# Two biased cross-attentions with 77 keys, rebuilt on 32-row and 32-column tiles of TensorE

## What was changed

Keys, queries and values take another layout. Queries of all four batches are projected first and kept. The keys are stored with four heads of a group of 32 rows side by side (`Kz`), so that a tile's scores are four products of 32 rows each, all 16 heads at once. The values are masked to 32 columns per group of four heads (`Vm`), a matrix of ones of the same shape gives the sums (`Sm`), and both write 32-column quarters of one bank, already transposed, so the transposes of the output are gone and the division acts on 128 x 128 elements. The first half of a tile goes through eight exponentials, one per head with the negated maximum as bias; the second half is subtracted by GpSimd and exponentiated in one. VectorE subtracts nothing. Bias and mask have four buffers, the transposed probabilities four, padded to 640 columns. The hardware loops are written out.

```diff
-                    ins_ = pe.matmul(bank(2 * (u % 2) + j)[:, 0:4 * KC], qT_s[:, t * P:t * P + P],
-                                     Kbd[:, ds(b, 1), h:h + 4, :].rearrange("p a h k -> p (a h) k"),
+                for g in range(4):
+                    at = slice(32 * g, 32 * g + 32)
+                    ins_ = pe.matmul(bank(g)[:, 0:4 * KC], qT_s[at, n * P:n * P + P], Kz_s[at, b, :],
+                                     start=True, stop=True)
...
-                for c, n in enumerate(rows_of):
-                    ins_ = pe.matmul(bank(6)[:, 0:72], pT_s[0:n, u % 2, c * P:c * P + P],
-                                     Vbd[0:n, ds(b, 1), u % 2, c, :, :].rearrange("p a h e -> p (a h) e"),
-                                     start=(c == 0), stop=(c == NCH - 1))
+                for sums in range(2):
+                    for r in range(3):
+                        for g in range(4):
+                            half, a = divmod(g, 2)
+                            c = 2 * a + r
+                            ins_ = pe.matmul(bank(6)[32 * g:32 * g + 32, sums * P:sums * P + P],
+                                             Sm[:, a, r, :] if sums else Vm[:, b, g, r, :],
+                                             pT_s[:, 2 * (n % 2) + half, c * P:c * P + P], start=(r == 0), stop=(r == 2))
...
+            queries(0)
+            queries(1)
+            scores(0)
+            queries(2)
+            queries(3)
+            for n in range(1, NT + 3):
+                if n < NT:
+                    scores(n)
+                if n <= NT:
+                    turn_probs(n - 1, 0)
+                if n >= 6 and n % T == 2:
+                    project((n - 6) // T)
+                if 2 <= n <= NT + 1:
+                    av(n - 2)
+                if n <= NT:
+                    turn_probs(n - 1, 1)
...
+            def probs_by_head(n):
+                u = 2 * n
+                act.wait_ge(s_max, first + u + 1)
+                for h in range(HH):
+                    head = sc_s[:, u % 4, h * KC:h * KC + KC]
+                    ins_ = act.activation(head, head, ACT.Exp, bias=nm_s[:, u % 4, h:h + 1])
+                ins_.then_inc(s_probs, 1)
...
+            def copy_pT(n, half):
+                act.wait_ge(s_turned, first + 2 * n + half + 1)
+                if n >= 2:
+                    act.wait_ge(s_av, use * NT + n - 1)
+                act.copy(pT_s[:, 2 * (n % 2) + half, :], bank(4, 2)[:, 0:NCH * P]).then_inc(s_pT, 1)
...
+            for n in range(NT + 1):
+                if n < NT:
+                    probs_by_head(n)
+                if n >= 1:
+                    copy_pT(n - 1, 1)
+                if n < NT:
+                    probs(n)
+                    copy_pT(n, 0)
...
+            def divide(n):
+                dve.wait_ge(s_av, use * NT + n + 1)
+                t = n % T
+                step(dve.reciprocal(sw["rec"], bank(6)[:, P:2 * P]))
+                dve.tensor_tensor(oT_s[:, t * P:t * P + P], bank(6)[:, 0:P], sw["rec"], ALU.mult).then_inc(s_oT, 1)
...
+            for n in range(NT + 3):
+                if n < NT:
+                    add_bias(n, 0)
+                    add_bias(n, 1)
+                    max_of(n, 0)
+                    max_of(n, 1)
+                if n in (1, 2, 3):
+                    values(n)
+                if 2 <= n <= NT + 1:
+                    divide(n - 2)
+                if n >= 6 and n % T == 2:
+                    residual((n - 6) // T) if use else add_input((n - 6) // T)
...
+            for n in range(NT):
+                subtract_max(n)
+                if use == 1 and n + 2 < NT:
+                    mask(n + 2)
```

More of the change, by code:

```diff
@@ L388, in flamingo_kernel @@
[L388 to L394, removed]
@@ L395, in flamingo_kernel @@
-        U = 2 * T
+        bias_s = sw["bias"].rearrange("p (n h k) -> p n h k", n=4, h=H)
+        mask_s = sw["mask"].rearrange("p (n k) -> p n k", n=4)
+        maskf = sw["maskf"].rearrange("p (n k) -> p n k", n=4)
+        sc_s = sw["sc"].rearrange("p (n k) -> p n k", n=4)
+        nm_s = sw["nm"].rearrange("p (n h) -> p n h", n=4)
+        pT_s = sw["pT"].rearrange("p (n k) -> p n k", n=4)
+        oT_s = sw["oT"]
+        x1 = sw["x1"].rearrange("p (t d) -> p t d", t=T)
+        o_s = sw["o"].rearrange("p (n d) -> p n d", n=T)
@@ L433, in kv_pool, with values_bias @@
             pool.memset(vs[:, :, NCH - 1, :], 0.0).then_inc(vs_zero, 1)
[L434 to L443, removed]
+            for a in range(2):
+                ins_ = pool.tensor_copy(Sm[:, a].rearrange("p r (j e) -> p r j e", e=DK),
+                                        head_of_key[:, 2 * a:2 * a + 3, 4 * a:4 * a + 4].unsqueeze(3)
+                                        .to_broadcast([P, 3, 4, DK]))
+            ins_.then_inc(ones_set, 1)
+        def values_bias(pool, use, b):
+            pool.wait_ge(kv_out, use * B + b + 1)
+            pool.tensor_tensor(vs[:, b], vs[:, b], row(SMALL[use] + "_bv").unsqueeze(1).to_broadcast([P, NCH, D]),
+                               ALU.add).then_inc(kv_bias, 1)
         def kv_tensor(pe, use, done):
@@ L478, in kv_scalar @@
                 act.copy(vs[:, b, 0:4, :], bank(a + 1).rearrange("p (c d) -> p c d", c=4)).then_inc(kv_out, 1)
[L480 to L515, removed]
         def load_matrices(sp, i):
@@ L524, in attend_sync @@
             sp.wait_ge(turn_done, done)
[L526 to L551, removed]
-        def attend_pool(pool, step, use, done):
[L554 to L559, removed]
-                pool.wait_ge(bias_in[t % 2].sem, bias_in[t % 2].at(g, 16 * (t // 2 + 1)))
-                pool.tensor_tensor(bias_s[:, t % 2], bias_s[:, t % 2],
-                                   maskf[:, t % 2].unsqueeze(1).to_broadcast([P, H, KC]), ALU.add)\
-                    .then_inc(masked.sem, 1)
-            def power(b):
-                pool.wait_ge(f_var.sem, f_var.at(b, 0))
-                pool.tensor_tensor(rstd[:, 0:T], varr[:, 0:T], expo[:, 0:T], ALU.pow).then_inc(f_rstd.sem, 1)
[L569 to L573, removed]
-                    if by_pool(use, u):
-                        pool.wait_ge(s_max.sem, s_max.at(g, u + 1))
-                        subtract_max(pool, g, u)
-                    if use == 1 and u % 2 == 0 and u // 2 + 1 < T:
-                        mask(b, g, u // 2 + 1)
-                    if use == 0 and u == 6 and not first:
-                        power(b)
-            per = T if use == 1 else 0
-            if use == 1:
-                values_bias(pool, use)
-            turn(0, True)
-            with step.loop(B - 1, per, 1) as b:
-                turn(b, False)
@@ new lines, in attend_sync @@
+            for n in range(NT):
+                if n >= 4:
+                    sp.wait_ge(s_added, use * 2 * NT + 2 * (n - 4) + 2)
+                sp.dma_start(bias_s[:, n % 4:n % 4 + 1], ins["bias"][n:n + 1].rearrange("a p (h k) -> p a h k", h=H))\
+                    .then_inc(bias_in[n % 4], 16)
+                if use == 1:
+                    if n >= 4:
+                        sp.wait_ge(s_maskf, n - 3)
+                    sp.dma_start(mask_s[:, n % 4:n % 4 + 1].bitcast(I32), ins["mask"][n:n + 1].rearrange("a p k -> p a k"))\
+                        .then_inc(mask_in[n % 4], 16)
+                if use == 0 and 3 < n < 3 + len(MAT_PARTS):
+                    load_matrices(sp, n - 3)
@@ new lines, in attend_pool, with keys, mask, subtract_max @@
+        def attend_pool(pool, step, use, done):
+            first = use * 2 * NT
+            def keys(b):
+                pool.wait_ge(kv_out, use * B + b + 1)
+                pool.tensor_tensor(Kz_s[:, b].rearrange("p (j k) -> p j k", j=4),
+                                   kT_s[:, b:b + 1, :].to_broadcast([P, 4, KC]),
+                                   head_in_group[:, :].unsqueeze(2).to_broadcast([P, 4, KC]), ALU.mult).then_inc(s_keys, 1)
+            def mask(n):
+                pool.wait_ge(mask_in[n % 4], 16 * (n // 4 + 1))
+                pool.tensor_scalar(maskf[:, n % 4], mask_s[:, n % 4].bitcast(I32), 0, MASKED, ALU.is_equal, ALU.mult)\
+                    .then_inc(s_maskf, 1)
+                pool.wait_ge(bias_in[n % 4], use * 64 + 16 * (n // 4 + 1))
+                pool.wait_ge(s_maskf, n + 1)
+                pool.tensor_tensor(bias_s[:, n % 4], bias_s[:, n % 4], maskf[:, n % 4].unsqueeze(1).to_broadcast([P, H, KC]),
+                                   ALU.add).then_inc(s_masked, 1)
+            def subtract_max(n):
+                u = 2 * n + 1
+                pool.wait_ge(s_max, first + u + 1)
+                heads = sc_s[:, u % 4, 0:HK].rearrange("p (h k) -> p h k", h=HH)
+                pool.tensor_tensor(heads, heads, nm_s[:, u % 4].unsqueeze(2).to_broadcast([P, HH, KC]), ALU.add)\
+                    .then_inc(s_shift, 1)
+            def power(b):
+                pool.wait_ge(f_var, b + 1)
+                pool.tensor_tensor(rstd[:, 0:T], varr[:, 0:T], expo[:, 0:T], ALU.pow).then_inc(f_rstd, 1)
```

(173 more changed lines are left out.)

223 lines of the change are left out of this document (30 added, 193 removed).

## The computation

```python
q = split_heads(x_n @ Wq + bq)                 # (4, 16, 512, 8)
k = split_heads(ctx @ Wk + bk)                 # (4, 16, 77, 8)
v = split_heads(ctx @ Wv + bv)
s = einsum('bhqd,bhkd->bhqk', q, k) * 8 ** -0.5 + bias     # bias (4, 16, 512, 77)
s = where(mask == 0, MASKED, s)                # layer 2 alone
o = merge_heads(softmax(s) @ v) @ Wo + bo
```

## Where the time went without the edit

| | us |
|---|---|
| median of three executions | 2102.15 |
| the profiled execution, its span | 2102.93, 2101.2 |
| first biased attention: first scores on the chain, last row scaling of its layer norm | 23.38 to 145.81 |
| second: first piece of its chain on GpSimd, last projection on the chain | 1239.07 to 1399.98 |
| TensorE busy from 47 to 100 us, granted clock | 49.73 of 53.00, 0.97 |
| TensorE busy from 1290 to 1330 us, granted clock | 32.70 of 40.00, 0.94 |
| TensorE busy from 1235 to 1260 us, granted clock | 12.10 of 25.00, 0.66 |
| GpSimd busy from 1330 to 1370 us | 21.75 of 40.00 |

### Its profile

One profiled execution on the slowest core, in us unless ns is written; L12 is line 12 of the kernel. 1 busy time (PEld: TensorE's weight loads), 2 busy tenths in 40 slices (PEclk: granted clock), 3 DMA queues, 4 the chain that ended last, 5 costly groups with the idle time before them and its releaser, 6 DMA issues.

```text
span 2101.2 us, 33278 instructions
## 1 busy us (share of the span) xinstructions
PE 1806.6 (86%) x12050; PEld 1270.8 (60%) x12050; DVE 1112.7 (53%) x2849; ACT 888.6 (42%) x1951; POOL 478.5 (23%) x601
## 2 busy tenths in 40 slices
PE   6976175999999999997888957869999996979998
PEld 5754044577677776784456745656666654257776
DVE  7746765565564664663776658763333333142223
ACT  3434321465564563663764433322222221633433
POOL 3441101143242341443224345520000003000000
PEclk9978555999999999999999979969999998979999
DMA  6300000000000000000000012210000000000000
GB/s 245 97 24 0 0 1 0 1 2 2 1 2 1 1 2 1 2 2 1 1 1 1 1 39 76 78 43 1 31 15 15 29 1 0 1 21 21 20 20 20
DMA packets 11349, 43.00 MB, mean 20 GB/s; under 512 B 3424, under 2 KB 3552, under 8 KB 10720
## 3 DMA queue, kind: packets, MB, share of 16 engines
q1 hardware_dynamic: 11232, 41.44, 5.8%
HBM read 40.39 MB, written 1.05 MB: 20 GB/s over the span
## 4 chain that ended last, share of the span: by engine, by line
PE 71%; DVE 11%; issue 9%; POOL 6%; ACT 2%; DMA 0%; DVEq 0%; POOLq 0%; SPq 0%; ACTq 0%
PE psum L2302 11%; PE psum L1439 7%; PE psum L1393 7%; PE psum L1400 6%; PE psum L2283 5%; PE psum L2285 5%; PE psum L2290 5%; PE psum L1367 3%; DVE xn L238 2%; POOL work L561 1%; PE psum L622 1%; PE psum L1407 1%; PE psum L1448 1%; PE psum L1373 1%; POOL rstd L282 1%
## 5 line engine op out<-in xcount | busy, mean ns | idle before, releaser
L1344 POOL TENSOR_SCALAR work<-work 128x589 f32<-128x589 f32 x256 | 191.3, 761 | 390.5 <-DVE work L1549 390.5
L2302 PEld LDWEIGHTS psum<-work 128*128 128x128 f32 x2048 | 237.5, 192 | 26.8 <-issue 26.8
L1544 DVE TENSOR_SCALAR_CACHE_REDUCE work<-psum 128x589 f32<-128x589 f32 x256 | 190.9, 766 | 111.7 <-PE psum L1393 111.7
L2302 PE MATMUL psum<-work 128*128 128x128 f32 x2048 | 237.7, 275 | 0.0
L1493 ACT ACTIVATE work<-work 128x589 f32<-128x589 f32 x256 | 200.3, 790 | 50.7 <-DVE work L1544 50.3
L2331 ACT ACTIVATE work<-psum 128x512 f32<-128x512 f32 x128 | 76.4, 597 | 247.0 <-PE psum L2285 247.0
L1393 PE MATMUL psum<-work 64*128 64x384 f32 (+1 forms) x1024 | 161.9, 434 | 3.4 <-DVE work L1544 3.4
L2397 DVE TENSOR_TENSOR work<-work,psum 128x512 f32<-128x512 f32 x128 | 88.0, 688 | 133.5 <-ACT work L2331 133.2
L1439 PE MATMUL psum<-work 128*64 128x128 f32 (+1 forms) x2560 | 154.2, 275 | 0.7 <-DVE work L1555 0.4
L1439 PEld LDWEIGHTS psum<-work 128*64 128x64 f32 (+1 forms) x2560 | 138.8, 136 | 17.5 <-issue 16.1
L1501 ACT COPY work<-psum 128x512 f32<-128x512 f32 x192 | 100.1, 595 | 96.4 <-PE psum L1400 96.4
(11 more groups left out here) (367 smaller groups left out, 3103.0 us busy)
## 6 DMA issues: line engine op xcount, KB each, us to landing
work<-in_bias_dram SPq DMA_DIRECT2D x32, 616.0 KB, 3.8
work<-in_experts_dram SPq DMA_DIRECT2D x8, 768.0 KB, 4.3
work<-in_experts_dram SPq DMA_DIRECT2D x8, 514.0 KB, 3.6
mats<-in_mats_dram SPq DMA_DIRECT2D x1, 2560.0 KB, 12.7
mats<-in_mats_dram SPq DMA_DIRECT2D x1, 2048.0 KB, 17.2
rows<-in_rows_dram SPq DMA_DIRECT2D x1, 1160.0 KB, 7.9
x<-in_x_dram SPq DMA_DIRECT2D x1, 1024.0 KB, 5.9
out_dram<-x SPq DMA_DIRECT2D x4, 256.0 KB, 2.4
```

Source lines behind the costliest of these rows:

```text
L1344: pool.tensor_scalar(probs, probs, rec_a[:, d % T, j:j + 1], 1.0, ALU.mult, ALU.mult)\
L1544: dve.tensor_scalar(pr_a[:, d % T, j, :], psum[:, scores_at(j)], -1.0, None, ALU.mult, ALU.min, accum_out=nm_a[:, d % T, j:j + 1]).then_in ...
L2302: ins_ = pe.matmul(bank(4 + i % 2)[:, t * P:t * P + P], h_m[:, i % 2, f, t * P:t * P + P], wts[:, e, off + f * P:off + f * P + P], start=( ...
```

## A guess before measuring

It took TensorE to bound the first attention and a chain through GpSimd's mask addition the second; at 5.3 and 5.0 us a tile they give back 25 and about 55 us, forecast 2024 us, range 1995 to 2062.

## Measured

Run time went down by 3.3%.

The kernel after takes 2030.81 us (median of four), the kernel before 2102.66 us in the same comparison: ratio 0.9666, 95% interval 0.9647 to 0.9684, 72 us less. The profiled execution spans 2028.7 us, 72.5 less than that of before.

| | before | after |
|---|---|---|
| first attention, us | 121.1 (24.72 to 145.81) | 100.1 (27.19 to 127.29) |
| second attention, us | 150.5 (1253.29 to 1403.75) | 102.0 (1229.14 to 1331.09) |
| from the second's layer norm on GpSimd to its first bias addition | 23.8 (from 1229.50) | 18.0 (from 1211.18) |

The account below looks back on a forecast made before the run.

Parts of the forecast that it names:

- start and tail: Both attentions, outside the steady tiles: about 13 us each, beside 5.3 us a tile in the first and 5.0 in the second.
- this collision: Second attention before: GpSimd's mask addition takes 2.79 us, with VectorE's half subtractions held to 3.14 us beside it.
- small tiles of the array overlap: TensorE, both attentions: scores 0.6 us, values and sums 1.4 to 2.8, so 4 to 5.4 us a tile instead of 7.
- losing case: TensorE's clock falls to half, 32-wide groups don't overlap, a tile costs 11 us, kernel 2130 us; chance of slower 0.04.
- The division: VectorE, each tile: a wider division, estimated at 0.65 us, within about 5 us of work.
- no partner left to collide with: GpSimd, second attention: 1.22 + 0.58 + 2.79 us of work, and nothing to collide with.
- eight short exponentials: ScalarE, each tile: estimated at 0.25 us each, within 4.2 us of work plus waits.

## Review

### Why the prediction was right, and what in it was not

The prediction gave 2024 us, in a range of 1995 to 2062, with 25 us from the first attention and 55 from the second; the kernel takes 2030.8 us, with 21.0 us from the first attention, 48.5 from the second and 5.8 from the second's earlier start. The direction and the split between the attentions were right. The prediction counted the second attention from GpSimd's first piece; from there to the last residual it took 164.7 us and takes 110.3, 54.3 less. That this meets the 55 is in part luck. It expected 5.3 us a tile in the first attention and 5.0 in the second, with about 13 us each for start and tail, and its sum does not come out by one reading: 16 tiles give the 25 with 13 us for start and tail together, the 55 only with 26, and 25 and 55 off 2102 leave 2022, not 2024. Measured, the second attention takes 5.72 us a tile, 11.5 us more in all than forecast, and 18.8 us are left for start and tail, 7 less than the 26.

The main cause of the outcome, and the largest that a run shows alone, about 30 of the 72 us: in the second attention VectorE's subtraction of the maxima no longer stands behind GpSimd's mask addition. In the kernel before it took 0.80 to 0.98 us free and up to 3.15 beside a mask addition, and the division and, at a change of batch, the next queries stood behind it. Taken off VectorE alone, in the kernel before, by exponentiating one half head by head, that attention fell from 150.5 to 121.0 us and the kernel by 30 us, while the first attention kept its 120 to 121. The prediction named this collision and its 3.14 us. What it did not see is that the new order removes it too: with the subtraction put back on VectorE in the kernel after, it took 0.87 us and cost 4.5 us in that attention.

The Trainium skill, on its page "SBUF — State Buffer", section "SBUF: two separate sides", says that of a VectorE operation with two SBUF inputs and a GpSimd operation that reads SBUF, the one that starts first gets a shared port pair for its whole instruction and the other one is blocked. The trace agrees: the mask addition that started first took its 2.57 us, and the subtraction that started 0.07 us later took 3.15 against 0.98 us.

The remaining gain, about 20 us in each attention, is where a step failed. The prediction had TensorE fall from 7 to between 4 and 5.4 us a tile because small tiles of the array overlap, and the pace follow. TensorE did fall, from 6.4 us busy a tile to 4.3 in the first attention and 4.1 in the second, and the products did overlap: 0.80 us for all scores of a tile (estimated at 0.6), 1.52 for values and sums (estimated at 1.4 to 2.8). But the scores' part of it bought no time. With the scores over all 128 rows again, 2.24 us a tile (each score then a sum over four heads), the kernel took 2031.85 us, by its ratio to the kernel before (0.9631 against 0.9666) no longer than with 32. TensorE was then busy 5.03 us a tile in the first attention, still below the 5.40 that a tile took, with a granted clock of 1.00 instead of 0.88. So the lower clock, which the prediction held for its losing case, took back about half of the 1.44 us, and the rest became idle time of TensorE. With the scores on 32 rows alone, in the kernel before, it took 2132.55 us, 1.1% more than the kernel before, its granted clock at 0.53 in the first batch.

The overlap of the columns is worth more. With the scores on 128 rows and the sums issued in series, so that values and sums take 2.24 us a tile and not 1.52, TensorE is busy 99% of a window of the first attention and sets the pace at 5.78 us a tile: the kernel took 2046.23 us, 7.7 and 4.0 us more in the two attentions than with overlapping sums, about 10 us by the ratio above the kernel after. The products of the values still overlap there. No run put them in series; if they cost as much as the sums did, 0.72 us a tile, it would by estimate be 11.5 us more in an attention where TensorE sets the pace.

So how much of those 20 us is overlap stays open. What the traces show is that TensorE carries less and stands idle less. For eight tiles of the first attention it was busy 51.0 of 54.7 us before; with overlap in scores and sums taken back it is busy 45.7 of 46.2. Gone from the window are the queries (2.0 us), the transposes of the output (1.2) and part of the values, and most of the 3.7 us of gaps. The queries projected in their turn again, and evacuated by VectorE, cost 5.5 us in the first attention and none in the second, some 9 us by the ratio. The other parts (the output that comes out transposed, the deeper buffers, the loops written out) were not tried one by one; what each of them gives is not shown.

Two smaller terms were off. The division was put at 0.65 us a tile and takes 1.24 (0.95 the reciprocal, 0.29 the product). And GpSimd was said to have no partner left to collide with: the residual of a batch (128x512, both inputs in SBUF) is one, 2.70 and 2.08 us in two of the four batches instead of 0.75. The timeline of VectorE in the kernel after:

```profile
1268.90 2.70 DVE L700 SCALAR_TENSOR_TENSOR x<-work,tg,x 128x512 f32<-128x512 f32 x1
1271.52 1.49 DVE L677 TENSOR_TENSOR work<-psum,work 128x616 f32<-128x616 f32 x2
```

The bias addition of the next tile follows it at once. These 3.3 us are a part of why the second attention runs at 5.72 us a tile over its 15 whole steps (1229.14 to 1314.99 us) where 5.0 was predicted; the first runs at 5.43 over its 15 (27.19 to 108.61 us), where 5.3 was predicted. The eight short exponentials, put at 0.25 us each, take 2.10 us together, as estimated.

### What to carry to other kernels

Before an engine's work is made shorter, ask from the trace whether its clock will stay: TensorE's shorter scores came with a lower granted clock, and longer ones at full clock kept the same pace. Look for instructions whose duration has two values, as 0.98 and 3.15 us here; where one engine is held by another, moving the held work to a third engine or to another place in the order can be worth more than a faster product, as 30 us against none for the scores here. Two cures for one wait don't add up: a part that gives 30 us alone can give some 5 as the last one.

### What was unexpected of the hardware

TensorE was busy 93% of a batch and yet was granted 0.53 of its clock when its scores ran on 32 rows; with the same work on 128 rows it was busy 78% and was granted 1.00. The clock had fallen to 0.50 before the first of these scores, and in another run with full rows it did so as well; there it was 0.99 from 28 us on, while with 32 rows it stayed at 0.50 until 54 us. These runs don't tell what moves the level.

Two column quarters at a time are nearly as good as four: 24 products of 128 columns take 1.52 us with four quarters in turn, 1.76 with two, and 2.24 with half of them in series.

The reciprocal is slow and grows with its columns: 0.20 us for 8 and 0.95 for 128, 6.2 ns a column, where the product beside it takes 0.22 us for 64 and 0.29 for 128, about 1 ns a column. The Trainium skill, on its page "VectorE: DVE Perf Modes", section "First, the fixed hardware budget", says that the reciprocal is an iterated division; the trace agrees in kind, with 0.95 us against 0.29.
